# Routing steps between product and remainder, tile tables read out at units 22 and 23, expert weights cast in thirds

## The chip, the core and the metric

One core of one Trainium2 chip runs the program. TensorE (PE) multiplies matrices, VectorE (DVE), ScalarE (ACT) and GpSimd (POOL) work on elements, and SyncE (SP) issues the transfers. The metric is the device time of one execution in microseconds, as the median of several.

## What is computed

Four conditional layers act on x of shape 128 x 32 x 128 (batch, sequence, feature), each added to its input. The change lies in the first, a mixture of experts with one shared expert:

```python
rw = softmax(cond_8)                       # per batch, 8 experts
w, sel = top_k(rw, 2); w = w / w.sum()
mlp(x, g, u, d) = (gelu(x @ g) * (x @ u)) @ d      # H = 128, I = 512
out = sum over the 2 chosen experts of w * mlp(x, expert) + mlp(x, shared)
x = x + out
```

Three layers follow: a base product with low-rank adapters weighted by cond_8, a product with a matrix mixed per batch from 8 masked ones, and a gated layer whose expert is the argmax of cond_8.

## The kernel before

Every fp32 operand of a product is split in a rounded part (hi) and the remainder (lo), and a product is three matmuls (hi hi, hi lo, lo hi); `split_product` records them all at L1159.

**The shared expert** goes over 8 groups of 16 batches, each in 4 units of 128 inner columns: 32 units, n = 0 to 31. Unit n passes TensorE (gate and up products), ScalarE (gelu, L539), VectorE (`mul`, L864: gelu times up, in PSUM), ScalarE (`hi`, L545: cast to hi), VectorE (`lo`, L868: product less hi) and TensorE again (down). Each engine has its order written out. TensorE in `shared_group` (L1194): gate n+2, up n+2, down n; the up of n+2 and the down of n wait for `lo` of n. VectorE (loop at L892): `mul`, in every fourth unit the shared result (L873) of an earlier group, `lo`, and then at fixed n one of the routing steps: these small operations work out which batch goes to which expert, each waiting for the one before it. ScalarE (loop at L568): `hi` of n, gelu of n+1, in the first units the cast of a piece of x (`x_hi_part`), and a half of an expert's weights (`expert_hi`, L547).

**The experts' weights** (8 experts, 128 x 1536) go through the stage at the same time, in three buffers: SyncE loads an expert (`stage_expert`, L331), ScalarE casts it in two halves, GpSimd subtracts four parts (L436), and SyncE writes hi and lo to HBM (`write_expert`, L339). The load of expert e+3 and the write of e are issued when the parts of e are done; the cast of e waits for the load of e and the write of e-3. Halves are cast at units 3, 4, 6, 7, 9, 10 and so on to 24 and 25.

**Tile tables.** After its group 5, TensorE makes slot tables in PSUM banks 7 and 6 (L1218, L1219). VectorE reads bank 7 after unit 27 (`route_tables`) and bank 6 after unit 30 (`route_gathered_weights`), which raises `tables`. GpSimd waits for it (L438) after the experts' parts and gathers x of routed tiles 0 and 1 (`bring`, L450). SyncE, when all experts are written and the tiles' experts are known (L355, L356), reads the table and issues the load of a tile's weights (`bring_expert`, L364). TensorE, in the middle of group 7, waits for `tables`, runs matmuls whose output nobody reads (`keep_busy`, L1166), makes the late tables (L1284 to L1288), and begins routed tile 0, whose gate waits for the gathered x and for the tile's weights. 28 routed tiles of 12 batches follow, and then the other layers.

Of the kernel before, what the change touches and what calls it, by code (L numbers as in the profile page):

```python
# [36 lines left out]
P = 128  # L37
B, S, F = 128, 32, 128
E, I0, I3, R = 8, 512, 256, 16
# [12 lines left out]
NG = B // G  # L52
# [69 lines left out]
def build(nc, consts_d, cond_d, xt_d, w0_d, w1_d, cond_er_d, b1_d, w2_d, mask_d, condt_d, b2_d, w3_d, b3_d, out_d):  # L122
# [3 lines left out]
    with ExitStack() as ctx:  # L126
# [191 lines left out]
        def _(sp):  # L318
# [12 lines left out]
            def stage_expert(e):  # L331
                buf = (e + 1) % STAGES
                if e == 2:
                    sp.wait_ge(ws_lo, 2)
                if e >= STAGES:
                    sp.wait_ge(wx_lo, 4 * (e - STAGES + 1))
                sp.dma_start(stage[:, buf, :], w0_d[e]).then_inc(ld_w[buf], 16)

            def write_expert(e):  # L339
                sp.wait_ge(wx_lo, 4 * (e + 1))  # L340
                sp.dma_start(wx_d[e], wx[:, e % BUFS, :, :].bitcast(F32)).then_inc(wx_out[e % BUFS], 16)

            for e in range(STAGES):
# [76 lines left out]
        def _(pool):  # L420
# [9 lines left out]
                                   xt[:, g * G:(g + 1) * G, 0, :].bitcast(F32), ALU.subtract).then_inc(x_lo, 1)  # L430

            for e in range(E):
                pool.wait_ge(wx_hi, e + 1)
                for part in range(4):
                    a, b = part * W0 // 4, (part + 1) * W0 // 4
                    pool.tensor_tensor(wx[:, e % BUFS, 1, a:b], stage[:, (e + 1) % STAGES, a:b], wx[:, e % BUFS, 0, a:b].bitcast(F32),  # L436
                                       ALU.subtract).then_inc(wx_lo, 1)
            pool.wait_ge(tables, 3)  # L438
# [77 lines left out]
        def _(act):  # L516
# [27 lines left out]
                act.wait_ge(f_down, reusable(v))  # L544
                act.copy(hh[:, c, :], bank(2 * c + 1)).then_inc(f_hi, 1)  # L545

            def expert_hi(e, half):  # L547
                buf = (e + 1) % STAGES
                act.wait_ge(ld_w[buf], 16 * ((e + 1) // STAGES + 1))
                if e >= BUFS:  # L550
                    act.wait_ge(wx_out[e % BUFS], 16 * (e // BUFS))
                ins = act.copy(wx[:, e % BUFS, 0, half * W0 // 2:(half + 1) * W0 // 2],  # L552
                               stage[:, buf, half * W0 // 2:(half + 1) * W0 // 2])
                if half == 1:
                    ins.then_inc(wx_hi, 1)

            def gelu_tile(v, c):
                act.wait_ge(f_gate, v + 1)
# [9 lines left out]
            for n in range(VS):  # L568
                hi(n, n % 2)
                if n + 1 < VS:  # L570
                    gelu(n + 1, (n + 1) % 2)
                else:
                    gelu_tile(VS, 0)
                if n + 3 < NG:
                    x_hi_part(n + 3)
                for half in range(2 * E):
                    if n == 3 + 3 * half // 2:
                        expert_hi(half // 2, half % 2)

            def w3_hi_part(e, half):  # L580
                act.wait_ge(ld_w3[e], 16)
# [125 lines left out]
        def _(dve):  # L707
# [149 lines left out]
            def route_gathered_weights():  # L857
                dve.tensor_copy(wslot[:, :], ps[:, 6, 0:N0]).then_inc(tables, 3)
# [7 lines left out]
            def lo(v, c):  # L866
                dve.wait_ge(f_hi, v + 1)
                dve.tensor_tensor(hl[:, c, :], bank(2 * c + 1), hh[:, c, :].bitcast(F32), ALU.subtract).then_inc(f_lo, 1)  # L868
# [23 lines left out]
            for n in range(VS):  # L892
                mul(n, n % 2)
                if n >= 6 and n % 4 == 2:
                    shared_result((n - 6) // 4)
                lo(n, n % 2)
                if n == 3: route_counts()
                if n == 4: route_rounded()
                if n == 5: route_ends()
                if n == 6: route_lists()  # L900
                if n == 7: route_ranks()
                if n == 8: route_slots()
                if n == 9: route_positions()
                if n == 10: route_onehots()
                if n == 11: route_onehots3()
                if n == 12: route_weights()
                if n == 13: route_top()
                if n == 14: route_normalised()
                if n == 15: route_scaled()
                if n == 16: route_slot_weights()  # L910
                if n == 17: route_expert(0, T0, TB, expert0)
                if n == 19: route_expert(1, T3, TB3, expert3)
                if n == 27: route_tables()
                if n == 30: route_gathered_weights()


            lates = [0]
# [234 lines left out]
        def _(pe):  # L1152
# [41 lines left out]
            def shared_group(g, par):  # L1194
                for c in range(4):
                    to = (g, c + 2) if c < 2 else (g + 1, c - 2)
                    shared_gate(to[0], 4 * g + c + 2, to[1])
                    shared_up(to[0], 4 * g + c + 2, to[1])
                    shared_down(g, par, 4 * g + c, c)
# [10 lines left out]
            pe.matmul(ps[:, 7, 0:2 * E], before, pair[:, :], start=True, stop=True)  # L1210
            pe.matmul(ps[:, 7, 2 * E:4 * E], ones, pair[:, :], start=True, stop=True).then_inc(rank_done, 1)
            pe.wait_ge(ws_lo, 2)
            with pe.Fori(0, NG // 2 - 1) as i:
                shared_group(2 * i, 0)
                shared_group(2 * i + 1, 1)

            pe.wait_ge(sel_done, 3)
            pe.matmul(ps[0:1, 7, 0:N0], batch[:, 0:1], sel0[:, :], start=True, stop=True)  # L1218
            pe.matmul(ps[:, 6, 0:N0], kc[:, C_ONE:C_ONE + P], selw[:, 0, :], start=True, stop=True).then_inc(slots_done, 1)  # L1219
            shared_group(NG - 2, 0)  # L1220


# [55 lines left out]
                shared_down(g, 1, 4 * g + c, c)  # L1278

            pe.wait_ge(tables, 3)  # L1280
            keep_busy(22, bank(7), kb[:, 0:P], kb[:, :])

            pe.wait_ge(tables, 3)
            pe.matmul(ps[0:1, 7, 0:SL3], batch[:, 0:1], sel3[:, :], start=True, stop=True)  # L1284
# [193 lines left out]
```

## Time and profile before

| | us |
|---|---|
| median of 3 runs | 436.77 |
| the runs | 436.69, 436.77, 438.51 |
| profiled execution | 438.11 |
| span of the profile | 436.4 |
| mean granted clock of TensorE | 0.965 |

| engine | busy us | share of the span |
|---|---|---|
| PE | 385.1 | 88% |
| DVE | 300.3 | 69% |
| ACT | 243.7 | 56% |
| POOL | 239.2 | 55% |

The profile is of one execution; its times count from the start of the span. A busy share is a mean over stages that have different limits, so a stage is read by its own timeline, by its chain of waits, and by busy times within its stretch. The name behind an arrow in square brackets is what ended the idle time before an instruction; for a wait on several semaphores it is the one that came last by the profile.

### The profile page before, as it was taken

To read this page: it belongs to the slowest core of one execution; us is meant where nothing else is said; L and a number is where in the kernel's file an instruction comes from. 1 tells how busy PE (TensorE), PEld (TensorE's weight loads), DVE (VectorE), ACT (ScalarE), POOL (GpSimd) and SP (SyncE) were. 2 spreads that over 40 slices of the span, in tenths; PEclk is the share of its full clock that TensorE was granted. 3 is DMA by queue.
4 is the path that set the end of the run, shared out by engine and by line. 5 is a ranking of instruction groups with operands and counts; after the bars stand their busy time and mean duration, and the time that the engine had idled before them with its cause. 6 is when DMAs were issued, how large, how long until landed. Compare 5 with 4: busy or idle time off the path is not lost.

```text
span 436.4 us, 9420 instructions
## 1 busy us (share of the span) xinstructions
PE 385.1 (88%) x2287; PEld 321.9 (74%) x2289; DVE 300.3 (69%) x587; ACT 243.7 (56%) x607; POOL 239.2 (55%) x917
## 2 busy tenths in 40 slices
PE   7788877998988999999999999999899939998955
PEld 3566655766976778888889999997577619888845
DVE  3587777772777777777777767767867625777732
ACT  5555555742433445555555555555856375777742
POOL 1553463423475675757576686774486100666681
PEclk9699999999999999999999999999999977999997
DMA  7807787639456689898857667650600820777705
GB/s 265 346 9 259 268 327 230 280 152 401 171 191 239 250 272 300 308 242 267 273 196 271 214 234 280 229 205 2 240 38 2 353 84 2 308 307 315 300 1 192
DMA packets 17763, 96.27 MB, mean 221 GB/s; under 512 B 5186, under 2 KB 5738, under 8 KB 12906
## 3 DMA queue, kind: packets, MB, share of 16 engines
q1 hardware_dynamic: 17738, 95.98, 60.6%
q8 instruction: 10, 0.16, 0.2%
q14 instruction: 15, 0.12, 0.1%
HBM read 62.36 MB, written 15.47 MB: 178 GB/s over the span
## 4 chain that ended last, share of the span: by engine, by line
DVE 34%; issue 19%; ACT 18%; PE 16%; POOL 6%; POOLq 3%; DMA 1%; DVEq 1%; SPq 1%; ACTq 0%
DVE ps L879 14%; PE ps L1159 11%; ACT hidden_hi L564 10%; POOL residual L506 5%; DVE ps L864 4%; ACT hidden_hi L545 3%; DVE hidden_lo L883 3%; DVE hidden_lo L868 3%; ACT gelu_out L559 2%; DVE w_hi_lo L955 2%; PE ps L1335 2%; POOLq L498 1%; ACT w_bot L628 1%; PE ps L1429 1%; DMA b<-in_b_layer 1%
## 5 line engine op out<-in xcount | busy, mean ns | idle before, releaser
L1159 PE MATMUL ps<-tile_x,expert_weights 128*128 128x384 f32 x672 | 148.6, 345 | 10.4 <-DVE hidden_lo L883 8.0
L1159 PEld LDWEIGHTS ps<-tile_x,expert_weights 128*128 128x128 f32 x672 | 113.8, 188 | 28.7 <-DVE hidden_lo L883 23.5
L460 POOL TENSOR_TENSOR residual<-residual,tile_out 128x32 f32 x336 | 76.0, 264 | 62.3 <-DVE tile_out L889 62.3
L564 ACT CAST hidden_hi<-ps 128x384 fp32r<-128x384 f32 x112 | 53.8, 480 | 94.5 <-DVE ps L879 91.3
L883 DVE TENSOR_TENSOR hidden_lo<-ps,hidden_hi 128x384 fp32r<-128x384 f32 x112 | 62.5, 558 | 48.4 <-ACT hidden_hi L564 46.0
L1159 PE MATMUL ps<-hidden_hi,expert_weights 128*128 128x384 f32 x224 | 75.5, 337 | 1.0 <-DVE hidden_lo L883 1.0
L450 POOL CAST tile_x<-x_hi_lo 128x64 fp32r x336 | 63.0, 239 | 18.2 <-issue 18.1
L879 DVE TENSOR_TENSOR ps<-gelu_out,ps 128x384 f32<-128x384 f32 x112 | 62.4, 557 | 8.4 <-ACT gelu_out L559 6.6
L1159 PE MATMUL ps<-x_hi_lo,shared_weights 128*128 (+1 forms) x192 | 57.3, 427 | 12.3 <-DVE hidden_lo L868 10.6
L506 POOL TENSOR_TENSOR residual<-residual,tile_out 128x32 f32 x184 | 39.6, 252 | 45.1 <-ACT tile_out L675 30.6
L559 ACT ACTIVATE gelu_out<-ps 128x384 f32<-128x384 f32 x112 | 55.7, 498 | 6.8 <-PE ps L1159 6.8
L1159 PEld LDWEIGHTS ps<-x_hi_lo,shared_weights 128*128 128x128 f32 x192 | 36.9, 199 | 27.3 <-DVE hidden_lo L868 16.6
L1159 PE MATMUL ps<-tile_x,tile_weights 128*128 128x256 f32 x276 | 40.6, 300 | 11.5 <-issue 7.5
L436 POOL TENSOR_TENSOR expert_weights<-weight_stage,expert_weights 128x384 fp32r<-128x384 f32 x32 | 31.9, 1028 | 30.6 <-ACT expert_weights L552 30.6
L1159 PEld LDWEIGHTS ps<-tile_x,tile_weights 128*128 128x128 f32 x276 | 36.6, 202 | 15.6 <-issue 15.1
L1159 PEld LDWEIGHTS ps<-hidden_hi,expert_weights 128*128 128x128 f32 x224 | 42.1, 188 | 1.7 <-DVE hidden_lo L883 1.7
L545 ACT CAST hidden_hi<-ps 128x512 fp32r<-128x512 f32 x32 | 18.8, 586 | 35.2 <-DVE ps L864 30.5
L1159 PE MATMUL ps<-hidden_lo,expert_weights 128*128 128x384 f32 x112 | 37.7, 337 | 0.0
L868 DVE TENSOR_TENSOR hidden_lo<-ps,hidden_hi 128x512 fp32r<-128x512 f32 x32 | 22.1, 692 | 17.5 <-ACT hidden_hi L545 17.1
L1159 PE MATMUL ps<-hidden_hi,shared_weights 128*128 128x512 f32 x64 | 26.3, 411 | 0.0
L1124 DVE TENSOR_TENSOR hidden_lo<-ps,hidden_hi 128x512 fp32r<-128x512 f32 x23 | 15.9, 692 | 15.0 <-ACT hidden_hi L670 15.0
L864 DVE TENSOR_TENSOR ps<-gelu_out,ps 128x512 f32<-128x512 f32 x32 | 22.1, 690 | 2.6 <-PE ps L1159 2.1
(161 smaller groups left out, 534.4 us busy)
## 6 DMA issues: line engine op xcount, KB each, us to landing
expert_weights<-expert_weights_split SPq DMA_DIRECT2D x28, 1536.0 KB, 6.6
tile_weights<-w_hi_lo SPq DMA_DIRECT2D x23, 770.5 KB, 3.6
expert_weights_split<-expert_weights SPq DMA_DIRECT2D x8, 1536.0 KB, 8.8
weight_stage<-in_w_layer SPq DMA_DIRECT2D x8, 768.0 KB, 5.7
w_hi_lo<-in_w_layer SPq DMA_DIRECT2D x8, 384.0 KB, 7.6
x_raw<-in_x_feature SPq DMA_DIRECT2D x4, 512.0 KB, 6.3
x_slots<-in_x_feature SPq DMA_DIRECT2D x1, 2048.0 KB, 7.6
out<-out_rows SPq DMA_DIRECT2D x8, 256.0 KB, 2.2
```

The lines of the kernel that those rows point to most:

```text
L436: pool.tensor_tensor(wx[:, e % BUFS, 1, a:b], stage[:, (e + 1) % STAGES, a:b], wx[:, e % BUFS, 0, a:b].bitcast(F32), ALU.subtract).then_in ...
L450: last = pool.tensor_copy(xs[:, par, :, q, :], xt[:, bass.ds(rows[q], 1), :, :].rearrange("p a k s -> p (a k) s"))
L460: last = pool.tensor_tensor(row, row, zs[:, par, q, :], ALU.add)
L506: last = pool.tensor_tensor(row, row, zs3[:, par, q, :], ALU.add)
L545: act.copy(hh[:, c, :], bank(2 * c + 1)).then_inc(f_hi, 1)
L559: act.activation(gt[:, c, 0:NT], bank(2 * c, NT), ACT.Gelu_apprx_tanh).then_inc(f_gelu, 1)
L564: act.copy(hh[:, c, 0:NT], bank(2 * c + 1, NT)).then_inc(f_hi, 1)
L864: dve.tensor_tensor(bank(2 * c + 1), gt[:, c, :], bank(2 * c + 1), ALU.mult).then_inc(f_mul, 1)
L868: dve.tensor_tensor(hl[:, c, :], bank(2 * c + 1), hh[:, c, :].bitcast(F32), ALU.subtract).then_inc(f_lo, 1)
L879: dve.tensor_tensor(bank(2 * c + 1, NT), gt[:, c, 0:NT], bank(2 * c + 1, NT), ALU.mult).then_inc(f_mul, 1)
L883: dve.tensor_tensor(hl[:, c, 0:NT], bank(2 * c + 1, NT), hh[:, c, 0:NT].bitcast(F32), ALU.subtract).then_inc(f_lo, 1)
L1159: last = pe.matmul(out, w[a], m[b], start=start and n == 0, stop=stop and n == 2)
```

## The change

The routing steps of a unit stand between its `mul` (and shared result) and its `lo` instead of behind `lo`. `route_tables` comes at unit 22 instead of 27, `route_gathered_weights` at 23 instead of 30. TensorE makes the slot tables after group 4 instead of group 5; its loop over pairs of groups runs twice instead of three times, and groups 4, 5 and 6 are written out. The matmuls of `keep_busy` ahead of the late tables are 6 instead of 22. An expert is cast in three thirds of 512 columns, at units 3 + 5k/6 rounded down for third k of 24 (3, 3, 4, 5, 6, 7, 8, 8, 9 and so on to 22), and each third raises `wx_hi`. GpSimd subtracts six parts of 256 columns instead of four of 384, two behind each third. SyncE's counts follow (6 per expert).

```diff
@@ stage_expert, write_expert (SyncE)
-                    sp.wait_ge(wx_lo, 4 * (e - STAGES + 1))
+                    sp.wait_ge(wx_lo, 6 * (e - STAGES + 1))
...
-                sp.wait_ge(wx_lo, 4 * (e + 1))
+                sp.wait_ge(wx_lo, 6 * (e + 1))
@@ GpSimd
             for e in range(E):
-                pool.wait_ge(wx_hi, e + 1)
-                for part in range(4):
-                    a, b = part * W0 // 4, (part + 1) * W0 // 4
+                for part in range(6):
+                    if part % 2 == 0:
+                        pool.wait_ge(wx_hi, 3 * e + part // 2 + 1)
+                    a, b = part * W0 // 6, (part + 1) * W0 // 6
@@ ScalarE
-            def expert_hi(e, half):
+            def expert_hi(e, third):
...
-                ins = act.copy(wx[:, e % BUFS, 0, half * W0 // 2:(half + 1) * W0 // 2],
-                               stage[:, buf, half * W0 // 2:(half + 1) * W0 // 2])
-                if half == 1:
-                    ins.then_inc(wx_hi, 1)
+                a, b = third * W0 // 3, (third + 1) * W0 // 3
+                act.copy(wx[:, e % BUFS, 0, a:b], stage[:, buf, a:b]).then_inc(wx_hi, 1)
...
-                for half in range(2 * E):
-                    if n == 3 + 3 * half // 2:
-                        expert_hi(half // 2, half % 2)
+                for third in range(3 * E):
+                    if n == 3 + 5 * third // 6:
+                        expert_hi(third // 3, third % 3)
@@ VectorE
-                lo(n, n % 2)
+
                 if n == 3: route_counts()
...
-                if n == 27: route_tables()
-                if n == 30: route_gathered_weights()
+                if n == 22: route_tables()
+                if n == 23: route_gathered_weights()
+                lo(n, n % 2)
@@ TensorE
-            with pe.Fori(0, NG // 2 - 1) as i:
+            with pe.Fori(0, NG // 2 - 2) as i:
                 shared_group(2 * i, 0)
                 shared_group(2 * i + 1, 1)
+            shared_group(NG - 4, 0)
 
             pe.wait_ge(sel_done, 3)
             pe.matmul(ps[0:1, 7, 0:N0], batch[:, 0:1], sel0[:, :], start=True, stop=True)
             pe.matmul(ps[:, 6, 0:N0], kc[:, C_ONE:C_ONE + P], selw[:, 0, :], start=True, stop=True).then_inc(slots_done, 1)
+            shared_group(NG - 3, 1)
             shared_group(NG - 2, 0)
...
-            keep_busy(22, bank(7), kb[:, 0:P], kb[:, :])
+            keep_busy(6, bank(7), kb[:, 0:P], kb[:, :])
```

## Rows read from the trace of the kernel before

**Rows 1.** Chain of waits, stretch 20 to 104 us, its shares by line.
```profile
by line: DVE ps L864 17.4%; PE ps L1159 17.2%; ACT hidden_hi L545 16.3%; DVE hidden_lo L868 15.3%; issue 10.9%; POOL tile_x L450 3.9%; DVE route_scratch L772 1.5%; POOLq L442 1.4%; DVE slot_tmp L843 1.3%; DVE slot_onehot L807 1.2%; DVE prod
```
**Rows 2.** Timeline of VectorE, units 23 and 24 (start us, us, engine, line, operation).
```profile
78.34 0.68 DVE L864 TENSOR_TENSOR ps<-gelu_out,ps 128x512 f32<-128x512 f32 x1
79.68 0.69 DVE L868 TENSOR_TENSOR hidden_lo<-ps,hidden_hi 128x512 fp32r<-128x512 f32 x1 [0.66 <-ACT hidden_hi L545]
80.29 0.69 DVE L864 TENSOR_TENSOR ps<-gelu_out,ps 128x512 f32<-128x512 f32 x1
```
**Rows 3.** Stretch table: PE, PEld, DVE, ACT, POOL busy, clock, DMA share, GB/s.
```profile
23.49:72.52 49.03, 40.09 (x154) 28.68 (x153) 39.77 (x77) 26.36 (x45) 23.55 (x23) 0.97 0.69 227
```
**Rows 4.** Timeline of VectorE, products of units 4 and 20, 17 in all.
```profile
23.49 0.70 DVE L864 TENSOR_TENSOR ps<-gelu_out,ps 128x512 f32<-128x512 f32 x1
...
72.52 0.68 DVE L864 TENSOR_TENSOR ps<-gelu_out,ps 128x512 f32<-128x512 f32 x1
```
**Rows 5.** Waits of SyncE's queue, 84 to 105 us (us in total, times, longest).
```profile
SPq L356 <- DMA expert_weights_split<-expert_weights: 4.7, 1, 4.7
```
**Rows 6.** Timeline of TensorE, 82 to 104 us.
```profile
82.54 0.30 PE L1218 MATMUL ps<-slot_onehot,constants_bf 128*1 128x336 bf16 x1
82.78 0.83 PE L1219 MATMUL ps<-slot_weighted,constants 128*128 128x336 f32 x2
...
86.98 0.40 PE L1159 MATMUL ps<-hidden_hi,shared_weights 128*128 128x512 f32 x1
...
95.47 0.40 PE L1159 MATMUL ps<-hidden_hi,shared_weights 128*128 128x512 f32 x1
...
96.89 4.70 PE L1166 MATMUL ps<-constants_bf 128*128 128x512 bf16 x21 [0.56 <-DVE slot_weight L858]
...
103.80 1.28 PE L1159 MATMUL ps<-tile_x,expert_weights 128*128 128x384 f32 x6 [1.81 <-issue]
```
**Rows 7.** Timelines of SyncE's issues and of GpSimd's gather for tile 0.
```profile
31.45 0.43 SPq L341 DMA_DIRECT2D expert_weights_split<-expert_weights  x1
...
89.71 0.33 SPq L341 DMA_DIRECT2D expert_weights_split<-expert_weights  x1
96.95 17.34 SPq L364 DMA_DIRECT2D expert_weights<-expert_weights_split  x4
...
97.84 2.37 POOL L450 CAST tile_x<-x_hi_lo 128x64 fp32r x12 [8.15 <-issue]
```
**Rows 8.** Timelines of GpSimd and of VectorE, steps of unit 8.
```profile
36.27 3.93 POOL L436 TENSOR_TENSOR expert_weights<-weight_stage,expert_weights 128x384 fp32r<-128x384 f32 x4 [5.25 <-ACT expert_weights L552]
...
38.32 0.94 DVE L794 TENSOR_TENSOR prod<-route_scratch,onehots 128x8 f32<-128x8 f32 x1
39.29 0.94 DVE L795 TENSOR_TENSOR prod<-route_scratch,onehots 128x8 f32<-128x8 f32 x1
```
**Rows 9.** Groups by line, ScalarE, 3 to 104 us (busy us, mean ns).
```profile
L552 ACT CAST expert_weights<-weight_stage 128x768 fp32r<-128x768 f32 x16 | 13.4, 835 | 0.0
...
L524 ACT CAST x_hi_lo<-x_raw 128x512 fp32r<-128x512 f32 x8 | 4.8, 615 | 0.3 <-DMA x_raw<-in_x_feature 0.3
```
**Rows 10.** Stretch table again: first loads, one expert's load and write, lone write.
```profile
9.00:20.00 11.00, 8.27 (x26) 5.94 (x25) 7.30 (x23) 7.32 (x14) 4.25 (x3) 0.74 1.02 410
...
50.00:57.40 7.40, 6.55 (x26) 4.70 (x27) 6.27 (x16) 3.87 (x8) 3.82 (x4) 1.00 0.93 314
...
90.50:94.50 4.00, 4.00 (x18) 3.20 (x17) 2.69 (x5) 2.17 (x4) 0.00 (x0) 1.00 0.94 393
```
**Rows 11.** DMA issues, 29 to 38 us (KB each, us to landing).
```profile
expert_weights_split<-expert_weights SPq DMA_DIRECT2D x1, 1536.0 KB, 10.2
```
**Rows 12.** Granted clock (stretch table, after POOL) and two idle times of TensorE (timeline).
```profile
31.40:34.80 3.40, 3.40 (x10) 2.53 (x9) 2.83 (x6) 2.22 (x4) 0.00 (x0) 0.52 0.74 168
...
30.30 0.98 PE L1159 MATMUL ps<-x_hi_lo,shared_weights 128*128 x3 [1.77 <-DVE hidden_lo L868]
...
65.06 0.98 PE L1159 MATMUL ps<-x_hi_lo,shared_weights 128*128 x3 [1.64 <-DVE hidden_lo L868]
```

## The prediction

> **What bounds the kernel now.** I read four views. First the chain that ended last, cut to the stretch that the change touches (20 to 104 us, the shared expert) [rows 1]: VectorE's product (L864), ScalarE's cast (L545) and VectorE's remainder (L868) take nearly half of it together, with TensorE at 17%. That is a ring, not an engine at its limit. Then the timeline of a unit without routing work [rows 2]: product at 78.34, remainder at 79.68, next product at 80.29. One turn is 1.95 us, and in it VectorE stands idle for 0.65 us while ScalarE casts. Third, the table by stretch [rows 3]: from unit 4's product to unit 20's [rows 4] it takes 49.03 us, where 16 bare turns would take 31.2. The other 17.8 us are the routing steps, which stand behind the remainder and delay the next product. TensorE is busy for 40.1 of the 49.03 us. Fourth, the end of the stage [rows 5, 6, 7]: TensorE meets the first routed matmul at 103.80, after 1.81 us of idling that the profile puts down to "issue". GpSimd's gather for tile 0 was done by 100.2; what came at that moment are the weights of tile 0. The write of expert 7 is issued at 89.71, SyncE waits 4.7 us for it, reads the tile table, and issues the first tile load at 96.95; 6.85 us later TensorE starts. So the end is 14.1 us behind the last remainder of expert 7, and the last cast of expert 7 sits at unit 25.
>
> **Part 1, routing steps in the gap.** Of units 4 to 19, twelve have steps and a free gap; 6, 10 and 14 have the gap filled by the shared result (L873), 18 has no steps. Eight of the twelve spend more than 0.65 us on steps and save 0.65 each; units 7, 9, 13, 15 spend 0.41, 0.40, 0.59, 0.40 and save that (spacings of products between the two ends of rows 4, less 1.95). Sum 7.0 us. Unit 3 ends with three short steps ahead of 23.49; I count 0.5, a little under unit 13 with its three (0.59).
>
> The steps are not cheap everywhere. Two multiplications of 8 columns in unit 8 took 0.94 us each, as long as the pieces of 0.98 us (3.93 / 4) that GpSimd was subtracting then [rows 8]. Such waits make some 7.3 us of the 17.8 (an estimate over ten steps of 0.6 to 1.3 us, these two among them, less what such an operation takes elsewhere in the timeline, 0.16 to 0.55). After the change a piece is 256 columns instead of 384: between 0.66 (in proportion) and 0.98 us (if all of it were fixed cost); I take 0.68, since the trace shows no large fixed part. But GpSimd is denser: 48 pieces of 0.68 are 32.6 us in some 46, 71%, against 48% now [rows 3]. 7.3 x (0.68/0.98) x (71/48) = 7.5: the waits stay what they are, and I count no change. Bounds: none of them left (-7.3), or each of the 40 steps of units 4 to 19 waits a whole piece (rival 2).
>
> The Trainium skill, page "SBUF — State Buffer", section "Who interferes with whom", says that a VectorE instruction with two SBUF inputs and a GpSimd one that reads SBUF exclude each other for a whole instruction, and that issue order decides who blocks. The two rows of unit 8, 0.94 us each beside pieces of 0.98, agree; by that rule taken to its end, rival 2 is the sum.
>
> **Part 2, thirds.** A half costs ScalarE 0.835 us, 512 columns 0.615 [rows 9]. With cast and gelu (some 1.2 us) a half makes a turn of 2.0, a third 1.8, under the ring's 1.95. Units 3, 8, 13 and 18 get two thirds: 2.4, so 0 to 0.45 each; 0.5 us in all is my choice, since steps or the shared result hide part.
>
> So unit 20's product moves from 72.52 to 72.52 - 7.0 - 0.5 + 0.5 = 65.5.
>
> **Part 3, tables at units 22 and 23, experts done at unit 22.** From unit 20 on no steps feed the ring, and TensorE paces: nine matmuls a unit at (95.47 - 86.98) / 36 = 0.236 us make 2.12 against 1.95 [rows 6]. It starts unit 21's up product with remainder 19, at about 65.6, and has before the first routed gate: 96 matmuls (up 21 and down 19, then nine each of units 22 to 31) x 0.236 = 22.6; the slot products, now before group 5, 82.54 to 83.61 = 1.07; six matmuls that keep it busy, 4.70/22 x 6 = 1.3, which used to lie in the wait and now lie on the path; the late tables, 0.4 (101.99 less 101.59). Sum 25.4, end at 91.0. The table's readout (some 1.0 us, in a gap that the shared result fills) delays unit 22 by that, and the ring makes it up by unit 28 (0.17 a unit); the weights' copy, 0.5, lies in unit 23's gap. The readout also waits for the slot products, with remainder 22 queued behind it, and behind that up 24; but TensorE runs them before up 22, for which product 22 waits anyway.
>
> Does anything come later than 91.0? Weights of tile 0: unit 22's product at 69.4, last third done 2.5 later, two pieces 1.4: 73.3, and the 14.1 us of the chain: 87.4. Cover 3.6 us. GpSimd's gather: it waits for tables (72) and its own last piece (73.3), then reads its rows and copies for 2.4 us [rows 7]: some 77. Nothing is queued behind that wait but the adds of routed tiles. SyncE has only the tile loads queued behind its waits. What lies behind TensorE's wait for the tables is the first tile itself.
>
> So the first routed matmul moves from 103.80 to 91.0, 12.8 us. The routed tiles and all behind follow each other, and nothing in them is tied to absolute time; I carry the shift through. The profiled execution took 438.11 (span 436.4 and 1.7 around it) and lies 1.3 over the median 436.77; the shift goes on the median: **424.0**.
>
> **Rival 1, DMA paces the casts (428.0).** ScalarE's cast of expert e waits for the write of e-3, and while it waits the casts and gelus of the ring are queued behind it. Loading and writing one expert took 7.4 us from an empty queue (314 GB/s); at the rates of the first loads (410 GB/s) and of a lone write (393) the 0.79 and 1.57 MB take 1.9 + 4.0 = 5.9 [rows 10]. The write of expert 0 is issued at 31.45 and lands 10.2 later [rows 7, 11]; expert 4's, four turns behind, at 65.3 with 5.9 us each, at 71.2 with 7.4. The first cast of expert 7 wants it at 65.5 + 1.7 = 67.2. With 5.9 there is no wait, with 7.4 one of 4.0, and all behind it is late by that: 428.0. The slow start of those 7.4 us belongs to an empty queue, so I lean to about 6.2.
>
> The Trainium skill, "DMA: Bandwidth & Descriptors", section "Two DMAs through the same engine are not ordered", says that descriptors of one queue start in order. By it a load queued behind a write waits for it and the turns add up, as in the sum of this rival; no run here shows two experts queued.
>
> **Rival 2, steps blocked by denser subtraction (433.8).** If each of the 40 steps costs 0.68 + 0.03, they cost 28.4, less 12 gaps of 0.65 = 20.6 against 17.8: unit 20 comes at 75.3 and the end at 100.8. For it: GpSimd's share. Against: in the kernel now the waits are far from that bound.
>
> **Rival 3, slower (440.4).** The same wait as rival 1, on the write of e-3, but with reads and writes of two experts thrashing each other. The kernel loses from 9.6 us an expert (246 GB/s) on: then the cast of expert 7 starts at 80.0 and eats the whole 12.8. At 10.5 us it gives 440.4. Against: the slowest full window is 7.4.
>
> **Rival 4, it gives nothing (437).** The steps move but TensorE falls to its lower clock between them: after 1.77 us idle the granted clock was 0.52 (1.2 GHz most of the time) from 31.4 to 34.8, after 1.64 us it stayed at 1.00, 2.4 GHz [rows 12]. One such spell costs 1.7 us; it would take seven. The longest idle that I expect is 1.5 us. Alone it is a bound of 1.7 on the forecast.
>
> **Chances.** Forecast (421 to 426) 0.66, rival 1 (426 to 430) 0.17, rival 2 0.10, rival 4 0.04, rival 3 0.03. Range 420.5 to 429.5: below, port waits that shrink (DMA then holds the casts at 65.3, 1.9 us earlier) and hidden keep-busy work; above, rival 1 with one low-clock spell. Faster by over 0.5% (2.2 us, about what can be told from no change) 0.93, same 0.04, slower 0.03.
>
> **What would show it.** Right: bare turns of 1.95 where steps are short; unit 20's product near 65.5; the first routed matmul near 91 with no idle for weights in front; SyncE's last expert write issued near 73. Rival 1: ScalarE idle on casts of experts 3 to 7, released by a DMA. Rival 2: VectorE steps of 0.68 throughout and unit 20 past 70. Wrong altogether if the routed stage behind did not keep the shift.

## The result, and the profile after

| | before | after |
|---|---|---|
| median us (lowest to highest, four runs each) | 436.84 (436.69 to 438.51) | 421.66 (420.61 to 422.06) |
| ratio, 95% interval | 1 | 0.964 (0.9611 to 0.967) |
| profiled execution us / its span | 438.11 / 436.4 | 421.55 / 419.5 |
| mean granted clock of TensorE | 0.965 | 0.974 |

The change takes 15.2 us off the median; 424.0 was forecast, so 2.3 us more came than the forecast has. Three instants of each trace carry the comparison: the product of unit 3, the product of unit 20, and the first routed matmul.

| stretch of the profiled execution (us) | before | after | gain | forecast |
|---|---|---|---|---|
| start to unit 3's product | 20.57 | 18.37 | 2.20 | 0 |
| unit 3 to unit 4 | 2.92 | 2.69 | 0.23 | 0.5 |
| unit 4 to unit 20 | 49.03 | 41.27 | 7.76 | 6.5 |
| unit 20 to the first routed matmul | 31.28 | 25.64 | 5.64 | 5.8 |
| first routed matmul to the end | 332.60 | 331.53 | 1.07 | 0 |

The stretch table of after, with the columns of [rows 3] (PE, PEld, DVE, ACT and POOL busy, clock, DMA share, GB/s): an early piece of the start, units 4 to 20, and unit 20 to the first routed matmul.

```profile
12.80:20.60 7.80, 6.97 (x29) 5.31 (x29) 5.74 (x11) 6.29 (x13) 4.83 (x4) 1.00 0.93 372
21.06:62.33 41.27, 36.43 (x145) 26.27 (x144) 38.99 (x78) 28.22 (x54) 31.29 (x43) 1.00 0.79 319
62.33:87.97 25.64, 25.52 (x108) 19.08 (x108) 19.14 (x31) 14.63 (x26) 9.54 (x32) 1.00 0.67 274
```

In the second row VectorE is busy for 38.99 of 41.27 us, against 39.77 of 49.03 before: its work is what it was, and 9.26 us of idling came down to 2.28. GpSimd's share went from 48% to 76% (31.29 / 41.27). In the third row TensorE is busy for 25.52 of 25.64 us: from unit 20 on it sets the pace.

The chain of after, cut to 20 to 88 us, its shares by line; it answers to [rows 1]. L863 is the product, L867 the remainder, L546 the cast.

```profile
by line: PE ps L1159 33.6%; DVE ps L863 15.7%; issue 13.8%; DVE hidden_lo L867 5.7%; ACT hidden_hi L546 3.5%; DVE residual L872 2.6%; DVE slot_weighted L834 2.0%; PE ps L1166 1.9%; DVE tile_compare L840 1.8%; DVE slot_tmp L842 1.6%; DVE til
```

The three lines of the ring had 49.0% and now have 24.9%; TensorE's line went from 17.2% to 33.6%. What the steps still cost stands in the names behind: they have become the chain of their units.

VectorE's timeline of after, units 8 and 9; its three multiplications (L792 to L794) are those of [rows 8], and each unit reads as product, steps, remainder. Under it GpSimd's pieces up to 33.09 us, 8.38 / 12 = 0.70 us each.

```profile
30.97 0.69 DVE L863 TENSOR_TENSOR ps<-gelu_out,ps 128x512 f32<-128x512 f32 x1
31.57 0.16 DVE L792 TENSOR_TENSOR prod<-route_scratch,onehots 128x8 f32<-128x8 f32 x1
31.76 0.65 DVE L793 TENSOR_TENSOR prod<-route_scratch,onehots 128x8 f32<-128x8 f32 x1
32.45 0.66 DVE L794 TENSOR_TENSOR prod<-route_scratch,onehots 128x8 f32<-128x8 f32 x1
33.14 0.69 DVE L867 TENSOR_TENSOR hidden_lo<-ps,hidden_hi 128x512 fp32r<-128x512 f32 x1
33.75 0.69 DVE L863 TENSOR_TENSOR ps<-gelu_out,ps 128x512 f32<-128x512 f32 x1
34.35 0.17 DVE L797 TENSOR_REDUCE pos<-prod 128x3 f32<-128x24 f32 x1
34.55 0.16 DVE L798 CAST slot_bf<-pos 128x1 bf16<-128x1 f32 x1
35.16 0.69 DVE L867 TENSOR_TENSOR hidden_lo<-ps,hidden_hi 128x512 fp32r<-128x512 f32 x1 [0.46 <-ACT hidden_hi L546]
35.77 0.69 DVE L863 TENSOR_TENSOR ps<-gelu_out,ps 128x512 f32<-128x512 f32 x1
```
```profile
24.71 8.38 POOL L437 TENSOR_TENSOR expert_weights<-weight_stage,expert_weights 128x256 fp32r<-128x256 f32 x12
```

Unit 9 has two short steps: they lie in the gap, 0.46 of it stays idle, and the turn is 35.77 - 33.75 = 2.02, nearly a bare one (1.95). Unit 8 has 1.47 us of steps and takes 2.78; there the remainder follows the last step with no idle. Two of its steps took 0.65 us where they took 0.94 [rows 8]: they are still as long as a GpSimd piece, and the piece got shorter.

TensorE's timeline of after at the end of the stage, which answers to [rows 6], and under it SyncE's issues, which answer to [rows 7].

```profile
86.17 1.47 PE L1166 MATMUL ps<-constants_bf 128*128 128x512 bf16 x6
87.56 0.24 PE L1286 MATMUL ps<-slot_onehot,constants_bf 128*1 128x184 bf16 x1
...
87.97 1.31 PE L1159 MATMUL ps<-tile_x,expert_weights 128*128 128x384 f32 x6
```
```profile
63.17 7.79 SPq L341 DMA_DIRECT2D expert_weights_split<-expert_weights  x2
77.85 1.92 SPq L364 DMA_DIRECT2D expert_weights<-expert_weights_split  x3
```

The first routed matmul has no idle time in front of it. Its weights are asked for at 77.85, against 96.95 before; they land 6.8 us later, at about 84.6, some 3.4 us ahead of their use.

### The profile page after: what moved, and what is told of

The parts are those of the page before. It is cut to its first block, busy times and chain, and to the rows that moved or that the text cites. A ratio compares the mean times of both kernels' runs of the same rounds, so it can differ in the third digit from the quotient of the medians.

```text
span 419.5 us, 9414 instructions
## 1 busy us (share of the span) xinstructions
PE 375.7 (90%) x2273; PEld 318.1 (76%) x2273; DVE 299.7 (71%) x587; ACT 244.6 (58%) x615; POOL 242.3 (58%) x933
## 4 chain that ended last, share of the span: by engine, by line
DVE 33%; issue 20%; PE 19%; ACT 16%; POOL 5%; POOLq 3%; DMA 1%; SPq 1%; DVEq 1%; ACTq 0%
DVE ps L878 14%; PE ps L1159 13%; ACT hidden_hi L563 10%; POOL residual L507 5%; DVE hidden_lo L882 3%; DVE ps L863 3%; ACT gelu_out L558 3%; DVE w_hi_lo L955 2%; PE ps L1337 2%; POOLq L499 2%; PE ps L1431 1%; ACT w_bot L627 1%; DMA b<-in_b_layer 1%; PE ps L1166 1%; POOLq L507 1%
## 5 line engine op out<-in xcount | busy, mean ns | idle before, releaser
L1159 PE MATMUL ps<-tile_x,expert_weights 128*128 128x384 f32 x672 | 147.1, 344 | 8.6 <-DVE hidden_lo L882 7.9
L1159 PE MATMUL ps<-x_hi_lo,shared_weights 128*128 128x512 f32 (+1 forms) x192 | 55.4, 418 | 7.8 <-DVE hidden_lo L867 5.4
L1159 PE MATMUL ps<-tile_x,tile_weights 128*128 128x256 f32 x276 | 39.5, 295 | 12.4 <-issue 7.2
L1159 PEld LDWEIGHTS ps<-tile_x,tile_weights 128*128 128x128 f32 x276 | 35.7, 197 | 16.3 <-issue 15.1
L437 POOL TENSOR_TENSOR expert_weights<-weight_stage,expert_weights 128x256 fp32r<-128x256 f32 x48 | 34.2, 741 | 11.7 <-ACT expert_weights L554 11.7
L546 ACT CAST hidden_hi<-ps 128x512 fp32r<-128x512 f32 x32 | 18.8, 588 | 24.6 <-DVE ps L863 24.5
L867 DVE TENSOR_TENSOR hidden_lo<-ps,hidden_hi 128x512 fp32r<-128x512 f32 x32 | 22.1, 689 | 9.0 <-ACT hidden_hi L546 8.5
L1159 PE MATMUL ps<-hidden_hi,shared_weights 128*128 128x512 f32 x64 | 25.2, 393 | 0.0
L863 DVE TENSOR_TENSOR ps<-gelu_out,ps 128x512 f32<-128x512 f32 x32 | 22.0, 686 | 0.6 <-PE ps L1159 0.4
```

The lines of the kernel that those rows point to most:

```text
L863: dve.tensor_tensor(bank(2 * c + 1), gt[:, c, :], bank(2 * c + 1), ALU.mult).then_inc(f_mul, 1)
L1159: last = pe.matmul(out, w[a], m[b], start=start and n == 0, stop=stop and n == 2)
```

## The experiments

Every kernel here computes the whole of the reference; the matmuls of keep_busy are read by nobody. The three instants again, for all of them ("3 to 20" is the time between the products of these units, "20 to routed" from there to the first routed matmul). The columns of the traces come from one execution each.

| kernel | median us (lowest to highest) | before, timed beside it | ratio, 95% interval | 3 to 20 | 20 to routed | sum |
|---|---|---|---|---|---|---|
| before, second trace | 438.71, one run | 438.47 | | 51.69 | 31.14 | 82.83 |
| e1_steps: steps moved | 427.41 (427.27 to 428.73) | 436.24 | 0.9805 (0.9755 to 0.9854) | 43.56 | 31.36 | 74.92 |
| e2_thirds: thirds alone | 436.17 (433.88 to 437.83) | 436.24 | 0.9984 (0.9956 to 1.0012) | 51.54 | 29.41 | 80.95 |
| e3_tables: tables alone | 439.03 (438.01 to 440.96) | 436.24 | 1.0066 (1.0041 to 1.009) | 51.68 | 31.52 | 83.20 |
| e4_halves: after less thirds | 428.94 (428.3 to 430.34) | 436.24 | 0.9834 (0.9782 to 0.9885) | 43.54 | 31.30 | 74.84 |
| e5_late_tables: after less tables | 426.89 (425.07 to 427.18) | 437.01 | 0.9749 (0.9697 to 0.98) | 44.22 | 29.09 | 73.31 |
| k22: after, keep_busy 22 | 424.13 (423.91 to 427.13) | 437.01 | 0.9721 (0.9663 to 0.978) | 43.89 | 29.10 | 72.99 |
| k0: after, no keep_busy | 420.88 (420.44 to 421.54) | 437.01 | 0.9622 (0.9574 to 0.9669) | 43.96 | 24.34 | 68.30 |
| best1: steps spread | 418.13 (418.0 to 418.53) | 437.01 | 0.9561 (0.9515 to 0.9607) | 40.93 | 24.35 | 65.28 |
| p3: after, pieces of 512 | 424.88 (423.62 to 427.37) | 438.47 | 0.969 (0.9645 to 0.9734) | 46.40 | 27.14 | 73.54 |
| p12: after, pieces of 128 | 425.28 (424.34 to 426.09) | 438.47 | 0.97 (0.968 to 0.972) | 46.79 | 25.65 | 72.44 |
| after, second trace | 420.12, one run | 438.47 | | 43.95 | 25.65 | 69.60 |

In the first traces the sums are 83.23 (before) and 69.60 (after). A second trace of each gave 82.83 and 69.60, so differences of half a microsecond and more in these columns can be read. The medians follow them less closely: a median less its sum lies anywhere from 350.5 (after, second trace) to 355.9 us (before, second trace), by what differs ahead of unit 3 and behind the first routed matmul (the last paragraphs on the prediction take that up).

> The kernel before once more, for its profile. Theory: product of unit 3 starts anywhere from 18.4 to 20.6, by how long the early spell of the lower clock is, as in the other traces, whose code is the same up to there; units 3 to the first routed matmul take 83 us as before. Rival (the change moved the start too): 20.6 again.

> The changed kernel once more, for its profile. Theory: product of unit 3 later than 18.4, between there and 20.6; units 3 to the first routed matmul 69.6 us again. Rival (the change moved the start): 18.4 again.

What follows from these two: the gain between unit 3 and the first routed matmul is 13.2 to 13.6 us. Unit 3's product came at 19.87 in the second trace of before, within the expected span, and at 18.47 in the second of after, which is what the rival said; whether the change moved it is taken up at the end of the next section. Both traces of before have a spell of lower clock inside units 4 to 20, at different places (0.97 in [rows 3], and again 0.97), and take 49.03 us for it both times; after has 1.00 there. That spell doesn't make the difference: e3_tables, which leaves the steps where they were, has no spell there (1.00) and takes as long from unit 3 to unit 20 (its stretch table, 51.68 against 51.69 and 51.95).

```profile
19.66:71.34 51.68, 41.97 (x165) 29.50 (x163) 41.64 (x81) 28.35 (x49) 24.91 (x24) 1.00 0.65 218
```

**Each part alone.** The steps go ahead of the remainder and nothing else is changed:

```diff
                 shared product ...
-                lo(n, n % 2)
+
                 if n == 3: route_counts()
...
                 if n == 30: route_gathered_weights()
+                lo(n, n % 2)
```

> Only the steps move into the gap (tables stay at units 27 and 30, halves stay). Theory (ring, then the chain behind the last expert): unit 20's product comes 7.5 us earlier than in the kernel before (12 gaps and unit 3), the last half at unit 25 with it, and the 14.1 us behind its last remainder follow unchanged: first routed matmul near 96, median near 429.3. Rival (the steps' own hiding is small, the early tables and experts give the gain): under 3 us, 434 or more. Rival (clock): besides the ring, a spell of the lower clock near 31 us goes away, 427 or less.

It took 8.3 us off the stretch and 8.8 off the median. All of it lies in units 3 to 20. From unit 20 on it took 31.36 us, as before, and waited as before: TensorE's timeline of this kernel at the first routed matmul, and SyncE's first tile load.

```profile
86.66 4.70 PE L1167 MATMUL ps<-constants_bf 128*128 128x512 bf16 x21
...
93.96 1.29 PE L1160 MATMUL ps<-tile_x,expert_weights 128*128 128x384 f32 x6 [2.19 <-issue]
```
```profile
87.21 2.78 SPq L364 DMA_DIRECT2D expert_weights<-expert_weights_split  x3
```

The weights set the end here, 6.75 us behind their issue. That is why the steps alone could not bring more: TensorE gets through its units faster than the weights of the last expert come.

The thirds alone, with 256 columns a piece on GpSimd, steps behind the remainder, tables at units 27 and 30, 22 matmuls in keep_busy:

```diff
...
-                for half in range(2 * E):
-                    if n == 3 + 3 * half // 2:
-                        expert_hi(half // 2, half % 2)
+                for third in range(3 * E):
+                    if n == 3 + 5 * third // 6:
+                        expert_hi(third // 3, third % 3)
```

> Only thirds and sixths, done at unit 22; steps behind the remainder and tables at 27 and 30 as before. Theory: the ring is as before, the weights of tile 0 could be there 9 us earlier, but the tables come at unit 30, near 96.6; then 22 keep-busy matmuls (4.7 us) and the late tables end near 102.0: 1.8 us gained, 435.0. Rival (thirds shorten ScalarE's turns and the GpSimd waits, and so the ring): 431 or less. Rival (denser subtraction blocks the steps): 438 or more.

The traced stretch got 2.3 us shorter, 1.9 of it behind unit 20; the median moved by 0.07 us, where 1.8 were expected, and the interval of the ratio holds 1. The thirds cost nothing that can be seen in units 3 to 20, and what they bring alone is not told from nothing by the times (by the interval, between 1.9 us faster and 0.5 slower). TensorE's timeline of this kernel shows what was hit next: the tile load is issued at 86.94 and lands 6.2 us later, at about 93.2, before TensorE has done its own work. Now the late routing weights (L857) release the keep_busy matmuls, and these 22 are on the path.

```profile
96.36 4.70 PE L1165 MATMUL ps<-constants_bf 128*128 128x512 bf16 x21 [0.57 <-DVE slot_weight L857]
101.39 1.31 PE L1158 MATMUL ps<-tile_x,expert_weights 128*128 128x384 f32 x6
```

The tables alone, with keep_busy at 6, steps behind the remainder, experts in halves:

```diff
-                if n == 27: route_tables()
-                if n == 30: route_gathered_weights()
+                if n == 22: route_tables()
+                if n == 23: route_gathered_weights()
...
-            with pe.Fori(0, NG // 2 - 1) as i:
+            with pe.Fori(0, NG // 2 - 2) as i:
...
+            shared_group(NG - 4, 0)
...
+            shared_group(NG - 3, 1)
...
-            keep_busy(22, bank(7), kb[:, 0:P], kb[:, :])
+            keep_busy(6, bank(7), kb[:, 0:P], kb[:, :])
```

> Only tables at units 22 and 23, the slot products before group 5 and 6 keep-busy matmuls; steps behind the remainder, halves to unit 25. Theory: the first routed matmul still waits for the weights of tile 0, 14.1 us behind the last remainder of expert 7, so no change: 436.8. Rival (the late table was what held the stage's end): 4 us or more gained, 433 or less.

Up to the first routed matmul nothing changed (83.20), as expected: the weights of the last expert set it. But the kernel was 0.7% slower. TensorE's timeline and the stretch table of this kernel, the idle time and the 9 us behind it:

```profile
102.86 1.94 PE L1159 MATMUL ps<-tile_x,expert_weights 128*128 128x384 f32 x5 [6.20 <-issue]
```
```profile
96.00:102.86 6.86, 0.67 (x5) 0.25 (x4) 0.40 (x1) 0.00 (x0) 0.00 (x0) 0.86 0.81 303
102.86:112.00 9.14, 9.14 (x38) 8.71 (x39) 4.27 (x8) 3.30 (x7) 0.00 (x0) 0.73 0.68 289
```

With six matmuls in place of 22, 6.20 us of the wait are idle, and TensorE is granted 0.73 for the next 9.14 us, all of which it is busy. At full clock that work would take 0.27 x 9.14 = 2.5 us less, an upper bound, since not all of it need go with the clock; 436.24 + 2.5 = 438.7, and 439.03 was measured. The 21 matmuls of e1_steps left 2.19 us idle, and the ten microseconds behind them show 1.00. So the keep_busy matmuls do a work of their own as long as the wait is there.

**After, less one part.** The kernel after with halves and four pieces in place of thirds and six (the second diff above, undone):

> The changed kernel with thirds undone (halves to unit 25, four parts). Theory: steps and tables without the early experts; the chain of 14.1 us behind unit 25 ends the stage as in the run with steps alone, first routed matmul near 96 to 97, median 429 to 430. Rival (thirds are small, the table is what counts): as the changed kernel, 422 to 424.

The steps' 8.4 us stayed, and from unit 20 the end was again at 31.30 us: the weights came late, TensorE idled for 5.58 us in front of the first routed matmul, and the clock fell behind it as in e3_tables.

```profile
94.39 2.26 PE L1160 MATMUL ps<-tile_x,expert_weights 128*128 128x384 f32 x6 [5.58 <-issue]
```
```profile
94.39:104.00 9.61, 9.61 (x37) 9.08 (x38) 4.17 (x8) 3.29 (x7) 0.00 (x0) 0.68 0.65 278
```

So the thirds, worth next to nothing alone, are worth 5.2 us of the traced stretch (and more by the low clock) once the steps have moved.

The kernel after with late tables and 22 keep_busy matmuls (the third diff, undone), and the kernel after with 22 matmuls and nothing else changed:

```diff
-            keep_busy(6, bank(7), kb[:, 0:P], kb[:, :])
+            keep_busy(22, bank(7), kb[:, 0:P], kb[:, :])
```

> Steps and thirds, with the tables back at 27 and 30, the slot products before group 6 and 22 keep-busy matmuls. Theory: the weights are early; unit 30's copy at 84.8, gather for tile 0 at 88.4, TensorE through its 22 matmuls and the late tables at 91.4: 3.4 us over the changed kernel, 425.1, all of it the keep-busy matmuls. Rival (the early readout itself is worth more): 427 or more. Rival (worth nothing, not even those): 422.

> The changed kernel with 22 keep-busy matmuls again. Theory (nothing is waited for at the end of the stage, so these matmuls lie on the path): 16 x 0.213 = 3.4 us later first routed matmul, median 425.1. Rival (they still lie in a wait for the tile's weights): as the changed kernel, 421.7.

Both took 29.1 us from unit 20 on, 3.45 more than after: 16 matmuls at 4.92 / 22 = 0.224 us are 3.6. In both, TensorE has no idle in front of the first routed matmul, so all 22 are on the path. Read out early or late, the tables make no difference in this stretch as long as keep_busy has 22 matmuls; what they are worth is that keep_busy can shrink. How much of the 3.45 us needs the early tables no run shows. An estimate from e5_late_tables: GpSimd's gather for tile 0 ended there at 91.1, and with 16 matmuls less TensorE would have come to the first routed matmul at about 93.74 - 3.45 = 90.3, so with late tables some 0.8 us would have been waited and the rest saved all the same. The medians of the two kernels differ by 2.8 us and their traces by 3.2: 1.6 of that stands ahead of unit 3 (20.43 against 18.80), where both do the same, and 1.3 behind the first routed matmul (331.56 against 330.31), which stays open.

And without any:

```diff
-            keep_busy(6, bank(7), kb[:, 0:P], kb[:, :])
```

> The changed kernel without keep-busy matmuls. Theory: 6 x 0.213 = 1.3 us earlier, 420.3; the weights of tile 0 land at 84.7, before TensorE asks for them. Rival (they keep the clock up for the routed tiles): a spell of the lower clock near 90 us, 422 or more.

The traced stretch is 1.30 us shorter, as 1.3 were counted for six of them, and no low-clock spell follows: TensorE comes to the first routed matmul without idling, so there is no wait left that they would have to cover. The median fell by 0.8 us against that of after; the two were timed beside different runs of before, and 0.9622 and 0.964 lie within each other's intervals.

**The pieces of GpSimd.** Is it the length of a piece that a step waits for, and is one piece the most? The kernel after with three pieces of 512 columns an expert, and with twelve of 128 (the diff is that of twelve; SyncE's counts follow in both):

```diff
-                for part in range(6):
-                    if part % 2 == 0:
-                        pool.wait_ge(wx_hi, 3 * e + part // 2 + 1)
-                    a, b = part * W0 // 6, (part + 1) * W0 // 6
+                for part in range(12):
+                    if part % 4 == 0:
+                        pool.wait_ge(wx_hi, 3 * e + part // 4 + 1)
+                    a, b = part * W0 // 12, (part + 1) * W0 // 12
...
```

> The changed kernel with GpSimd's subtraction in 3 pieces of 512 columns per expert instead of 6 of 256. Theory (a step with two SBUF inputs, or a copy, waits for the piece in flight, and these waits are some 6 of the 10.1 us that steps still cost between units 4 and 20): steps of up to 1.3 us, 3 to 4 us more, unit 20 near 66, 425 to 426. Rival (steps are slow for another reason, or the waits hide): within 1 us of the changed kernel.

> The changed kernel with 12 pieces of 128 columns per expert. Theory: waits of at most some 0.4 us a step, 2 us less between units 4 and 20, 419.5 to 420.5, less what GpSimd loses to more instructions (some 0.5 us an expert). Rival (the waits go by GpSimd's busy share and not by the length of a piece): 422 or more.

The costliest groups of GpSimd, 20 to 90 us (busy us, mean ns of one, idle before them): pieces of 512 columns in p3, of 256 in after, of 128 in p12.

```profile
L437 POOL TENSOR_TENSOR expert_weights<-weight_stage,expert_weights 128x512 fp32r<-128x512 f32 x24 | 30.9, 1303 | 18.8 <-ACT expert_weights L554 18.8
```
```profile
L437 POOL TENSOR_TENSOR expert_weights<-weight_stage,expert_weights 128x256 fp32r<-128x256 f32 x48 | 34.2, 741 | 11.7 <-ACT expert_weights L554 11.7
```
```profile
L437 POOL TENSOR_TENSOR expert_weights<-weight_stage,expert_weights 128x128 fp32r<-128x128 f32 x96 | 41.3, 473 | 7.4 <-ACT expert_weights L554 7.4
```

Pieces of 1.30 us in place of 0.74 cost 2.5 us in units 4 to 20 (43.81 against 41.27), a little under what was expected; some steps there took 1.2 to 1.4 us. Another 1.5 us came behind unit 20 (27.14): TensorE had idled for 2.30 us and was granted 0.83 over the next ten. So longer pieces make longer waits.

Shorter pieces did not pay, and that expectation missed. VectorE's timeline of p12 in units 8 and 10, and the one row in which the profile puts together GpSimd's pieces of that time:

```profile
33.84 0.38 DVE L793 TENSOR_TENSOR prod<-route_scratch,onehots 128x8 f32<-128x8 f32 x1
34.25 0.39 DVE L794 TENSOR_TENSOR prod<-route_scratch,onehots 128x8 f32<-128x8 f32 x1
...
38.50 5.48 DVE L801 TENSOR_SCALAR slot_onehot<-constants,pos 128x336 bf16<-128x336 f32 x1
44.01 0.57 DVE L802 SCALAR_TENSOR_TENSOR slot_onehot<-constants,pos,slot_onehot 128x336 bf16<-128x336 f32 x1
```
```profile
33.72 10.07 POOL L437 TENSOR_TENSOR expert_weights<-weight_stage,expert_weights 128x128 fp32r<-128x128 f32 x24
```

The two-input steps got as short as the pieces (0.38 and 0.39 us, pieces of 10.07 / 24 = 0.42), as expected. But one comparison (L801), 0.385 us long in the trace of before and 0.805 in after, took 5.48: it began in the middle of 24 pieces that followed each other without a gap and ended 0.19 us after the last of them, at 43.98 against 43.79. It saw 5.29 us, some 13 pieces, go by. Unit 10 took 7.8 us with it; the other 15 units from 4 to 19 took 36.5 together, against 38.15 in after. Had it taken the 0.4 of its neighbours, the kernel's 425.28 would be about 420.2 (an estimate, 5.1 us less), in the expected span. So a step does not wait for one piece at most. In a smaller way the trace of after has this too: its comparison L806 (39.49, 0.86 us) began some 0.05 us ahead of a piece's end and ended 0.1 after the next piece. A wait over many pieces is one instance, and whether it is the kind of operation (one input and a scalar, to bf16) or the unbroken run of pieces is not told apart here.

The Trainium skill, "SBUF — State Buffer", section "Who interferes with whom", gives the shared ports to whichever started first, for that whole instruction. The steps as long as one piece agree, 0.65 beside 0.70 and 0.38 beside 0.42 us; the 5.48 us do not follow from it, and there the measurement decides.

**A version that is faster than both.** If the steps cost only where they overflow the gap, they should be spread: into units that have a gap free and nothing in it. best1 leaves the thirds and tables as they are in after, drops keep_busy, and places the steps anew (the two expert tables split in two):

```diff
...
+                if n == 0: route_weights()
+                if n == 1: route_top()
+                if n == 2:
+                    route_normalised()
+                    route_scaled()
...
-                if n == 6: route_lists()
-                if n == 7: route_ranks()
...
+                if n == 7: route_lists()
+                if n == 8: route_ranks()
+                if n == 9: route_slots()
+                if n == 11: route_positions()
+                if n == 12: route_onehots()
+                if n == 13: route_onehots3()
+                if n == 15: route_slot_weights()
+                if n == 16: route_compare(0, T0, TB)
+                if n == 17: route_expert(T0, expert0)
+                if n == 19: route_compare(1, T3, TB3)
+                if n == 20: route_expert(T3, expert3)
...
-            keep_busy(6, bank(7), kb[:, 0:P], kb[:, :])
```

> A version that should beat both: steps only in units whose gap is free (the weights' steps at units 0 to 2, none at 6, 10, 14, 18), the two expert tables' steps in two halves each (units 16, 17, 19, 20), no keep-busy matmuls. Theory: the 10.1 us that steps still cost between units 4 and 20 fall by 3 to 4, unit 20 near 59, and 1.3 go with the keep-busy matmuls: 416 to 417.5. Rival (the casts then wait for DMA): cast of expert 7 held near 61.5, 418.5 to 420.5. Rival (steps at units 0 to 2 wait for GpSimd's pieces of x and delay the start): 420 or more.

It is the fastest, 418.13 us, 4.4% under before. Against k0, which differs from it in the steps' places alone, units 3 to 20 take 3.0 us less, and from unit 20 on it is the same (24.35 and 24.34). Part of the 3.0 can have gone to units 0 to 2, which now have the weights' steps: the first routed matmul comes 2.7 us earlier (85.22 against 87.90), and the medians differ by 2.75. The stretch table, units 4 to 20, and ScalarE's waits, 17 to 92 us (us in total, times, longest):

```profile
22.11:60.87 38.76, 36.29 (x148) 26.97 (x147) 36.17 (x65) 28.54 (x55) 30.45 (x42) 1.00 0.77 307
```
```profile
ACT expert_weights L554 <- DMA expert_weights_split<-expert_weights: 2.2, 3, 1.2
```

16 bare turns would be 31.2, so 7.6 us are still left on the steps, the shared results and the waits; and the casts of the experts now wait three times for a write, 2.2 us together, against once and 0.5 in after. That is rival 1 coming near.

## Why the prediction held, point by point

**What bounds it.** The ring was the bound from unit 4 to unit 20, and the end was held by the last expert's weights: e1_steps shows the two apart, as it shortened the first (51.7 to 43.6) and left the second at 31.4.

**The gaps.** 7.0 us were counted in units 4 to 19 and 0.5 in unit 3. e1_steps, where only the steps move, shows the gaps by themselves: 49.03 - 40.91 = 8.12 us from unit 4 to unit 20. So this term was put 1.1 too low; in after the thirds and the shorter pieces took 0.36 of it back (41.27 against 40.91). A gap holds more than the 0.65 us of idling that was counted: a step begins 0.60 us behind its product, 0.09 before the product's record ends (31.57 against 30.97 + 0.69), and the remainder of a bare turn 1.34 behind it [rows 2], which leaves 0.74 us for steps; 12 units with 0.09 are 1.1 (an estimate). In unit 3 the 0.5 hardly came: its turn is 2.69 and 2.70 in after against 2.92 and 2.66 in before.

Unit by unit the count does not hold. From before to after unit 4 gained 2.63 us, 17 gained 1.49 and 8 gained 1.45 where 0.65 were counted each, while 13 and 19 lost 0.13 and 0.36 and units 6 and 10, for which nothing was counted, 0.43 and 0.26 (spacings of products). A step that moves meets other pieces of GpSimd, which is the likely reason. That these differences came to little in the sum was luck.

**The waits on GpSimd.** 7.3 us of waits were to stay 7.5, shorter pieces against a busier GpSimd. The 40 steps of units 4 to 19 took 16.98 us before (9 of them over 0.6 us) and 17.70 after (15 over 0.6): up by 0.7, the waits did not shrink. The estimate was close in sum, while its parts were a little off: pieces back to back took 0.70 to 0.72 us, not 0.68, and GpSimd was at 76%, not 71%.

**The thirds.** 0.5 us was counted. With the steps behind the remainder none is seen (51.54 against 51.69 and 51.95); with the steps moved, 43.54 and 43.56 with halves stand against 43.89 to 44.22 with thirds: 0.3 to 0.7, with the other pieces of GpSimd in it.

**The end.** From unit 20 to the first routed matmul 25.5 was forecast, 91.0 less 65.5, and 25.64 measured. The parts answer too: product 20 to keep_busy 23.84 against 23.8 for 96 matmuls and the slots with the 0.1 before them, six matmuls 1.39 to their successor's start for 1.3, the late tables 0.41 for 0.4. The cover of the weights was put at 3.6 us and is 3.4. That the thirds and the tables bring their gain only together with the steps, and the tables only through keep_busy, was in the prediction's sum without being told as such; e2_thirds, e3_tables, e4_halves and e5_late_tables show it.

**The rivals.** Rival 1: ScalarE waited once for a write, 0.5 us; of the two prices for an expert's transfer, the low one held: the writes of experts 0 to 4 landed at 38.0, 43.7, 49.1, 54.7 and 61.5, on average 5.9 us apart. Two experts were queued there, as in that rival's sum, and its order shows: the load issued at 33.11 found the write of 29.34 still out until 38.0 and landed at 39.9, and the next two loads landed 1.7 and 1.9 behind a write as well, the one after them 3.1, where 1.9 was counted for a load. Rival 2: 15 of 40 steps over 0.6 us, not all; but its price was no bound, as p12 shows. Rival 3 had no place. Rival 4: no spell in units 4 to 20 (1.00), as expected, but p3, e3_tables and e4_halves show what one costs once the idle time is longer, 1.5 to 3 us.

**What was mis-sized.** 424.0 was forecast and 421.66 measured. Of the 2.3 us, the stretch from unit 3 to the first routed matmul has 0.4 to 0.8 (13.2 to 13.6 against 12.8), the gaps above all. The rest lies where both kernels do the same work, which the forecast carried at nothing. In the pair of profiled executions it is 2.20 us ahead of unit 3 and 1.07 behind the first routed matmul, and the profiled execution of before was itself 1.3 over its median. So the instants that the prediction named came some 3 us early in the trace, most of it from the start: unit 20's product at 62.33 for 65.5, the last expert write at 70.6 for 73, the first routed matmul at 87.97 for 91.0.

The start goes with the clock and not with the change. Unit 3's product came at 18.37 and 18.47 in the two traces of after and between 18.80 and 20.57 in the twelve others; but k22, k0 and e5_late_tables have the code of after up to there, and they have 18.80, 19.60 and 20.43. What orders the fourteen traces is the granted clock between 12.80 and 20.60 us: with 1.00 unit 3's product came at 18.37 and 18.47, with 0.78 at 18.80 to 19.94, with 0.57 to 0.59 at 20.36 to 20.57. The time from the first routed matmul to the end lies between 330.2 and 334.4, with no order by kernel that I could name; that part stays open.

## What to carry to other kernels

Where engines hand work around a ring, small work on one of them is free only in the gap where that engine waits for the next, and only up to the gap's length: place it between the two halves of the turn, and spread it (best1) before making it shorter. Ask of each part of a change what ends last without it: here the steps made the weights the bound, the thirds lifted that, and only then was filler work on TensorE a cost that could go. Filler that keeps the clock up is worth its time as long as there is a wait to fill (e3_tables), and nothing once the wait is gone (k0).

## What was not expected of the hardware

- A VectorE comparison stayed blocked for 5.48 us through some 13 GpSimd pieces of 0.42 us, while two-input steps in the same run of pieces got in after one (0.38 and 0.39 us). A wait over many pieces was seen once, in p12.
- A GpSimd subtraction has a fixed part: means of 473, 741, 1028 and 1303 ns for 128, 256, 384 and 512 columns, some 0.20 us and 2.15 ns a column (means beside a busy VectorE). The prediction saw no large fixed part and put a piece of 256 at 0.68; back to back it took 0.70 to 0.72.
- TensorE's clock after an idle time: 1.00 after 2.19 us (e1_steps, with keep_busy in front), 0.83 over ten microseconds after 2.30 us (p3), 0.73 and 0.68 over some nine after 6.20 and 5.58 us (e3_tables, e4_halves). Shares between 0.5 and 1.00 are 2.4 GHz for part of the stretch and 1.2 GHz for the rest.
- The first microseconds differ from run to run with the clock. Between 12.80 and 20.60 us, when the kernels do the same up to unit 3's product, the granted clock was 0.59 in the trace of before, 0.78 in that of k0 and 1.00 in that of after, and unit 3's product came at 20.57, 19.60 and 18.37:

```profile
12.80:20.60 7.80, 6.61 (x16) 5.01 (x17) 4.08 (x8) 4.87 (x9) 4.05 (x4) 0.59 0.96 379
```
```profile
12.80:20.60 7.80, 6.72 (x21) 5.07 (x22) 4.91 (x10) 5.15 (x10) 4.52 (x4) 0.78 0.93 368
```

The first of these rows is of before, the second of k0; that of after stands in the first section.
